# Two of eight row pairs multiplied plainly during the mix, six by Strassen's algorithm

## The edit

Pairs 2 and 4 are no longer multiplied by Strassen's algorithm. Each of their four output blocks (D11, D21, D12, D22) is 24 matmuls on the raw weight blocks, run between the tiles of the mix; VectorE adds the bias and parks it in place of the tile's y, and masks it and adds x later. The other six pairs go by Strassen's algorithm, in the order 6, 7, 0, 1, 3, 5; of their products only P1 and P2 of pair 6 are multiplied beside the mix's last scores. All four raw weight blocks now are split during the mix, and T1 to T4 are written over the raw blocks. The sums S1 to S4 begin after the last even tile is lowered.

```
-PAIR_ORDER = [2, 4, 5, 6, 7, 0, 1, 3]
+PLAIN = [2, 4]
+PAIR_ORDER = [6, 7, 0, 1, 3, 5]
+PRODUCTS = [("P1", 6), ("P2", 6), ("P1", 7), ("P2", 7), ("P5", 6), ("P5", 7), ("P6", 6), ("P6", 7), ("P1", 0), ("P2", 0)]
+PRODUCTS += [(p, s) for p in ("P7", "P4", "P3") for s in (6, 7)]
+for _s, _t in ((0, 1), (1, 3), (3, 5)):
+    PRODUCTS += [("P5", _s), ("P1", _t), ("P6", _s), ("P2", _t), ("P7", _s), ("P4", _s), ("P3", _s)]
+PRODUCTS += [(p, 5) for p in ("P5", "P6", "P7", "P4", "P3")]
...
+        for total, place in (("T1", "B11"), ("T3", "B12"), ("T2", "B22"), ("T4", "B21")):
+            w_raw[total] = w_raw[place]
...
-                if i == 6:
+                if i == 7:
+                    sp.wait_ge(assign_ready, 1)
                     load_w("B21")
+                if i == 8:
+                    load_w("B12")
                 if i == 9:
-                    load_w("B12")
-                if i == 11:
+                    sp.wait_ge(bias_spread, 4)
                     load_w("B22")
...
+                if i == 8:
+                    act.wait_ge(w_loaded["B12"], 16)
+                    round_w("B12")
+                    act.wait_ge(w_loaded["B22"], 16)
+                    round_w("B22")
                 upper(i)
...
+            def park(b, s):
+                dve.wait_ge(plain_done, PARKED_AT[b, s])
+                columns = rows_of(b, s)[1]
+                dve.tensor_tensor(parked(b, s), plain_bank(b, s)[:, :], ffn_bias[:, columns], ALU.add).then_inc(parked_ready, 1)
+
+            def finish_parked(b, s):
...
+                dve.scalar_tensor_tensor(out=bits(at), in0=bits(at), scalar=query_bits[:, i:i + 1], in1=row_bits[:, columns],
+                                         op0=ALU.bitwise_and, op1=ALU.bitwise_and).then_inc(masked, 1)
...
+                dve.tensor_tensor(at, at, x_parked[:, :], ALU.add).then_inc(added, 1)
...
+                if i == 12:
+                    park("D11", 4)
+                    diff_w("T2", "B22", "T1", 0, [w_diff["T3"], w_split["B22"]])
+                    park("D21", 4)
+                    diff_w("T2", "B22", "T1", 1, [w_diff["T3"], w_split["B22"]])
                 add_cond_bias(i)
                 centre(n)
+                if i == 8:
+                    split_w("B12", 0)
+                    split_w("B12", 1)
+                    dve.wait_ge(ffn_b_loaded[0], 16)
+                    park("D11", 2)
+                    split_w("B22", 0)
+                    split_w("B22", 1)
+                    park("D21", 2)
+                if i == 12:
+                    diff_w("T4", "B21", "T2", 0, [w_split["B21"]])
+                    find_hits(n)
+                    diff_w("T4", "B21", "T2", 1, [w_split["B21"]])
+                    park("D12", 4)
                 add_cond_bias(i + 1)
...
+            def plain_product(b, s):
+                k, column = b[1] == "2", b[2]
+                if s == PLAIN[0]:
+                    for row in "12":
+                        pe.wait_ge(w_split[f"B{row}{column}"], 2)
+                if PARKED_AT[b, s] <= 2:
+                    pe.wait_ge(bias_kept, 4)
+                else:
+                    pe.wait_ge(parked_ready, PARKED_AT[b, s] - 2)
+                a_hi, a_lo = y_hi[s % 2][:, k, :, :], y_lo[s % 2][:, k, :, :]
+                for c in range(FC):
+                    b_hi, b_lo = (parts[f"B{c // HC + 1}{column}"][:, c % HC, :] for parts in (w_hi, w_lo))
+                    for m, (a, w) in enumerate(((a_hi, b_hi), (a_hi, b_lo), (a_lo, b_hi))):
+                        mm = pe.matmul(plain_bank(b, s)[:, :], a[:, c, :], w, start=(c == 0 and m == 0), stop=(c == FC - 1 and m == 2))
+                mm.then_inc(plain_done, 1)
...
-                    if i in (8, 12, 14):
-                        whole_product("P2", i // 2 - 2)
+                    if i in (8, 12):
+                        plain_product("D12", i // 2 - 2)
+                        plain_product("D22", i // 2 - 2)
...
-                    if i in (7, 11, 13):
-                        whole_product("P1", i // 2 - 1)
+                    if i in (7, 11):
+                        plain_product("D11", i // 2 - 1)
+                        plain_product("D21", i // 2 - 1)
```

More of the change, by code:

```diff
@@ L56 @@
 SPLIT_AT = {product: n for n, product in enumerate(SPLITS)}
[L62 to L75, removed]
+TAKEN = [("B2", 6), ("C11", 6), ("B2", 7), ("C11", 7), ("W5", 6), ("EV", 6), ("X", 6), ("W5", 7), ("EV", 7), ("X", 7),
+         ("B2", 0), ("C11", 0), ("EU", 6), ("C22", 6), ("EU", 7), ("C22", 7), ("Q4", 6), ("C21", 6), ("Q4", 7), ("C21", 7),
+         ("C12", 6), ("C12", 7)]
+FINISHED = [("C11", 6), ("C11", 7), ("D11", 2), ("C11", 0), ("D12", 2), ("C22", 6), ("C22", 7), ("C21", 6), ("C21", 7),
+            ("C12", 6), ("C12", 7)]
+PARKED_LATE = {0: [("D21", 2), ("D22", 2)], 1: [("D11", 4), ("D12", 4)], 3: [("D21", 4), ("D22", 4)]}
+for _s, _t in ((0, 1), (1, 3), (3, 5)):
+    TAKEN += [("W5", _s), ("EV", _s), ("X", _s), ("B2", _t), ("C11", _t), ("EU", _s), ("C22", _s), ("Q4", _s), ("C21", _s),
+              ("C12", _s)]
+    FINISHED += [PARKED_LATE[_s][0], ("C11", _t), ("C22", _s), ("C21", _s), PARKED_LATE[_s][1], ("C12", _s)]
+TAKEN += [("W5", 5), ("EV", 5), ("X", 5), ("EU", 5), ("C22", 5), ("Q4", 5), ("C21", 5)]
+FINISHED += [("C22", 5), ("C21", 5), ("C12", 5)]
 KEPT_AT = {s: n + 1 for n, s in enumerate(s for p, s in PRODUCTS if p == "P1")}
@@ L80 @@
 BLOCKS = ("C11", "C22", "C21", "C12")
+PLAIN_BLOCKS = ("D11", "D21", "D12", "D22")
 TURN_OF = {}
@@ L84 @@
         TURN_OF[_b, _s] = sum(1 for b, s in TURN_OF if b == _b)
+PLAIN_FINISHED = [(b, s) for b, s in FINISHED if b in PLAIN_BLOCKS]
+PARKED_AT = {(b, s): 4 * m + n + 1 for m, s in enumerate(PLAIN) for n, b in enumerate(PLAIN_BLOCKS)}
 TAKEN_AT = {step: n + 1 for n, step in enumerate(TAKEN)}
@@ L99, in adaln_ffn_kernel @@
     assert C == D and PER * C == P and 2 * K == P and 2 * S == K and R == 2 * O and O == 2 * BANK and FC * P == T
-    assert PAIRS == len(PAIR_ORDER) and len(PRODUCTS) == 7 * PAIRS
+    assert PAIRS == len(PAIR_ORDER) + len(PLAIN) and len(PRODUCTS) == 7 * len(PAIR_ORDER)
     x_rows = x.rearrange("b c t -> (b c) t")
@@ L118, in adaln_ffn_kernel @@
         w_hi, w_lo, w_raw = {}, {}, {}
-        w_hi["B11"], w_lo["B11"] = sb("b11_hi", block_of_w, F32R), sb("b11_lo", block_of_w, F32R)
-        w_hi["B21"], w_lo["B21"] = sb("b21_hi", block_of_w, F32R), sb("b21_lo", block_of_w, F32R)
-        w_raw["B11"], = under(("b11_raw", block_of_w, F32))
-        w_hi["T1"] = sb("t1_hi", block_of_w, F32R)
+        for block_name in ("B11", "B21", "B22"):
+            w_hi[block_name] = sb(f"{block_name}_hi", block_of_w, F32R)
+            w_lo[block_name] = sb(f"{block_name}_lo", block_of_w, F32R)
@@ new lines, in adaln_ffn_kernel @@
+        w_hi["B12"], = under(("b12_hi", block_of_w, F32R))
+        w_hi["T1"] = sb("t1_hi", block_of_w, F32R)
+        w_lo["B12"], = under(("b12_lo", block_of_w, F32R))
+        w_hi["T2"] = sb("t2_hi", block_of_w, F32R)
+        y_hi1, = under(("y_hi1", [P, 2, FC, P], F32R))
+        w_hi["T3"] = sb("t3_hi", block_of_w, F32R)
+        y_lo1, = under(("y_lo1", [P, 2, FC, P], F32R))
+        w_hi["T4"] = sb("t4_hi", block_of_w, F32R)
+        w_raw["B11"], = under(("b11_raw", block_of_w, F32))
@@ L124, in adaln_ffn_kernel @@
+        w_lo["T1"] = sb("t1_lo", block_of_w, F32R)
+        w_raw["B12"], = under(("b12_raw", block_of_w, F32))
+        w_lo["T3"] = sb("t3_lo", block_of_w, F32R)
+        bias_rows, = under(("bias_rows", [2 * S, 4, BANK], F32R))
+        w_raw["B22"], = under(("b22_raw", block_of_w, F32))
+        w_lo["T2"] = sb("t2_lo", block_of_w, F32R)
         assign_i, = under(("assign_i", [K, O], I32))
-        w_raw["T1"], = under(("t1_raw", block_of_w, F32))
-        w_lo["T1"] = sb("t1_lo", block_of_w, F32R)
@@ L154, in adaln_ffn_kernel @@
             ("ones_rows", [P, P], F32R), ("cond_b_sb", [2 * S, D], F32), ("bias_parts", [2 * S, D], F32R), ("one_hot_subj", [2 * S, B], F32))
-        s1_keep = sb("s1_keep", [P, 2, HC, P], F32)
-        more = sb("more", [P, 4, BANK], F32)
+        s1_keep = sb("s1_keep", [P, HC, P], F32)
+        x_parked = sb("x_parked", [P, BANK], F32)
+        cent_parts = sb("cent_parts", [P, FC, 2, K], F32R)
+        hits = sb("hits", [P, TILES, K], BF16)
+        one_hot_assign = sb("one_hot_assign", [K, O], BF16)
         hit_any, = under(("hit_any", [K, P], BF16))
@@ L201, in e1_of, with parked @@
         def e1_of(s):
-            n = PAIR_ORDER.index(s) % 5
-            return late[:, n - 1, :] if 1 <= n <= 3 else more[:, n // 4, :]
+            return late[:, PAIR_ORDER.index(s) % 3, :]
+        def parked(b, s):
+            return flat(y_half(2 * s + (b[1] == "2"), b[2] == "2"))
         def rows_of(block, s):
@@ L329, in store, with load_parked, store_parked @@
                 sp.dma_start(out_rows[rows, columns], home(b, s)).then_inc(stored[b], 16)
+            def load_parked(b, s):
+                turn = PLAIN_FINISHED.index((b, s))
```

(272 more changed lines are left out.)

123 lines of the change are left out of this document (38 added, 85 removed).

## What the kernel has to compute

```
y    = einsum('bct,bcd->bdt', x, w[subjects]) + b[subjects]      # the mix; x is 32 x 64 x 1024, float32
dots = softmax(y @ centroids.T / 0.1); hits = dots > 0.01        # 64 clusters
query_sel = any(hits, axis=1)                                    # a bit for each of 2048 rows
row_sel   = any(hits, axis=0)[assignments]                       # a bit for each of 1024 columns
out  = x + where(query_sel[:, None] & row_sel[None, :], y @ weight.T + bias, 0)
```

## The kernel as it stood

| | |
|---|---|
| time, median of 3 runs | 249.56 us (247.56 to 250.03) |
| the profiled execution, its own time | 247.31 us |
| its span in the trace | 245.5 us |
| mean granted TensorE clock | 0.965 |
| TensorE (PE) busy | 220.2 us, 90% |
| VectorE (DVE) busy | 188.9 us, 77% |
| GpSimd (POOL) busy | 135.5 us, 55% |
| ScalarE (ACT) busy | 74.1 us, 30% |

### Profiler output for the unedited kernel

How to read it: one execution, slowest core, us unless ns; L and a number is a source line. 1 busy time by engine, 2 the same in 40 slices (tenths; PEclk the granted TensorE clock), 3 DMA queues, 4 the chain that set the end, 5 groups by cost and what they waited for, 6 DMA issues and landing times.

```text
span 245.5 us, 3217 instructions
## 1 busy us (share of the span) xinstructions
PE 220.2 (90%) x1140; PEld 186.9 (76%) x1140; DVE 188.9 (77%) x250; ACT 74.1 (30%) x116; POOL 135.5 (55%) x98
## 2 busy tenths in 40 slices
PE   6899865999898996889399999999999999999980
PEld 6789864899797975568278878888888888888870
DVE  7176958269999798999959999975766676949395
ACT  2154482043540627335212222232223222322100
POOL 1433330031845686959625984974975997955200
PEclk9999998999999997979979999999999999999997
DMA  4778999800000100011246445325225134233422
GB/s 136 234 241 313 388 359 331 315 0 4 0 0 3 44 0 0 0 45 43 85 144 207 163 168 165 141 92 170 83 85 164 67 121 120 86 128 132 129 85 85
DMA packets 17184, 31.17 MB, mean 127 GB/s; under 512 B 4176, under 2 KB 4432, under 8 KB 17168
## 3 DMA queue, kind: packets, MB, share of 16 engines
q1 hardware_dynamic: 16560, 29.90, 35.7%
q10 hardware_dynamic: 608, 1.07, 1.6%
HBM read 22.57 MB, written 8.39 MB: 126 GB/s over the span
## 4 chain that ended last, share of the span: by engine, by line
PE 53%; DVE 26%; SPq 7%; issue 6%; DMA 4%; ACT 3%; DVEq 0%
PE bank L944 49%; DVE t_lo L651 6%; SPq L270 3%; DMA mix_w<-cond_w_dram 3%; PE bank L875 3%; DVE y_all L634 3%; DVE y_lo L388 2%; DVE t_raw L661 2%; ACT y_hi L495 2%; SPq L266 2%; SPq L258 2%; DVE b_raw L661 1%; DVE hits L646 1%; DMA subj_i<-subjects_dram 1%; DVE bank L688 1%
## 5 line engine op out<-in xcount | busy, mean ns | idle before, releaser
L409 POOL TENSOR_TENSOR y_lo<-y_all,y_hi 128x512 fp32r<-128x512 f32 x40 | 57.1, 1428 | 37.8 <-ACT y_hi L578 37.4
L944 PE MATMUL bank<-t_hi,y_hi 128*128 128x512 f32 x128 | 52.4, 410 | 5.2 <-DVE t_lo L651 5.2
L944 PE MATMUL bank<-t_lo,y_hi 128*128 128x512 f32 x128 | 51.7, 404 | 0.0
L944 PE MATMUL bank<-t_hi,y_lo 128*128 128x512 f32 x128 | 51.5, 403 | 0.0
L578 ACT ACTIVATE y_hi<-y_all 128x512 fp32r<-128x512 f32 x40 | 25.3, 633 | 74.7 <-PE bank L944 74.7
L388 POOL TENSOR_TENSOR y_lo<-y_all,y_hi 128x1024 fp32r<-128x1024 f32 x8 | 19.1, 2393 | 48.4 <-ACT y_hi L495 48.4
L944 PE MATMUL bank<-b_hi,y_hi 128*128 128x512 f32 (+1 forms) x96 | 37.9, 395 | 5.1 <-DVE b_lo L651 4.1
L944 PE MATMUL bank<-b_lo,y_hi 128*128 128x512 f32 (+1 forms) x96 | 37.7, 392 | 0.0
L944 PE MATMUL bank<-b_hi,y_lo 128*128 128x512 f32 (+1 forms) x96 | 37.7, 392 | 0.0
L875 PE MATMUL bank<-mix_w,y_all 128*128 128x128 f32 x256 | 34.4, 291 | 3.4 <-issue 1.8
L875 PEld LDWEIGHTS bank<-mix_w,y_all 128*128 128x128 f32 x256 | 33.0, 206 | 5.4 <-issue 3.0
(11 more groups left out here) (96 smaller groups left out, 302.5 us busy)
## 6 DMA issues: line engine op xcount, KB each, us to landing
y_all<-x_dram SPq DMA_DIRECT2D x15, 512.0 KB, 5.9
y_all<-x_dram SPq DMA_DIRECT2D x26, 256.0 KB, 3.1
out_dram<-y_all SPq DMA_DIRECT2D x23, 256.0 KB, 2.1
b_raw<-ffn_w_dram SPq DMA_DIRECT2D x4, 1024.0 KB, 7.0
mix_w<-x_dram SPq DMA_DIRECT2D x8, 256.0 KB, 2.6
out_dram<-mix_w SPq DMA_DIRECT2D x8, 256.0 KB, 2.0
mix_w<-cond_w_dram SPq DMA_DIRECT2D x32, 16.0 KB, 4.3
cond_bias<-ffn_b_dram ACTq DMA_DIRECT2D x2, 256.0 KB, 6.5
```

The source lines that it names most:

```text
L409: pool.tensor_tensor(lo, left_source(product), hi.bitcast(F32), ALU.subtract).then_inc(left_lo, 1)
L944: mm = pe.matmul(bank[:, columns], a[:, c, :], b[:, c, columns], start=(c == 0 and m == 0), stop=(c == HC - 1 and m == 2))
```

## Measured

Slower: a run takes 3.9% more time than it did.

| | before | after |
|---|---|---|
| time, median | 249.31 us (247.56 to 250.03, 4 runs) | 258.89 us (257.97 to 258.93, 4 runs) |
| ratio | | 1.039 (95% interval 1.033 to 1.045) |
| profiled execution, its own time | 247.31 us | 258.92 us |
| its span | 245.5 us | 257.1 us |
| mean granted TensorE clock | 0.965 | 0.950 |

What follows compares the result with a forecast made beforehand. TensorE was taken to bound the end, taking turns with VectorE before. Gains of 13.0 us (9.8, 2.5, 0.7) against costs of 15.3 (5.5, 2.3, 5.5, 2) gave +2.3 on 249.56, rounded down to 251.3 us; range 245 to 257.

Steps and rivals of the forecast that it cites:

- The other way out that the forecast named: Whole kernel: splits ahead of need or hidden, end at full clock, only 5.5 against 13 us, about 244 us; over 1% faster 0.27.
- 24 more matmuls at 0.227 us, 5.5 us: TensorE's work: 672 matmuls in products become 696 in products and plain blocks, costing 5.5 us.
- The end is a run of matmuls without a pause: From 143 us before the change: one TensorE run of 396 matmuls in 90.04 us, 0.227 us each.
- First plain block, which needs two weight blocks split, 2.3 us later: Mix, first plain block: needs B11 and B21 split, not B11 alone; one pair of splits more, 2.28 us.
- The wait for the splits of B12 and B22, 5.5 us: Mix, third plain block: VectorE splits B12 and B22 only after tile 8's bias addition; TensorE idle 5.5 us.
- The wait of 2 us before the second plain pair: Mix, before the second plain pair: TensorE waits about 2 us for the lowered tile 9.
- TensorE's 9.8 us of idle time between 60 and 130 us: Mix, 60 to 130 us: TensorE's idle 1.8, 2.0, 2.2 and 3.8 us can pay for added work, 9.8 us gained.
- 2.5 us of slow clock given back: From 80 to 130 us: TensorE's clock of 0.89 to 0.91, half of its cost given back, 2.5 us.
- One VectorE addition less at the end, 0.7 us: End of the kernel: the last pair's order saves one VectorE addition, 0.7 us.

## Review

### Why the prediction was wrong

The forecast was 251.3 us, in a range of 245 to 257, most likely slower by over 1%; measured were 258.89 us against 249.31. The direction was right, the size was not, and the time lies outside the range. The other way out that the forecast named, about 244 us, was also mis-added: 5.5 us against 13 us on 249.56 us gives 242.1 us.

**The main cause of the slowdown is shown:** two plain blocks at a time hold TensorE for 11 us at a stretch, and VectorE and ScalarE, whose programs run in order, stood behind an instruction that waited for TensorE while the work that TensorE needed next lay right behind it. With two such pieces moved ahead, the splits of B12 and B22 and the exponentials, the changed kernel took 246.46 us, 12.4 us less, and was 1.0% faster than the one before (0.990, 0.987 to 0.994). With the splits moved alone it took 251.43 us, with the exponentials moved alone 256.03 us. Beside that stand the 24 more matmuls, which cost 5.3 us (253.57 us without them).

- **24 more matmuls at 0.227 us, 5.5 us: right.** Leaving them out gave 5.3 us, and 5.4 us with the waits removed. The Trainium skill ("TensorE: Matmul & The Clock Gate", Wait — 56ns, not 53.3ns?) puts matmuls of 512 columns 215.7 ns apart at the full clock and 426.7 ns at half; the trace shows 0.227 us and 0.427 us, so at half clock it agrees, and at full clock the measured step is 5% longer.
- **The end is a run of matmuls without a pause: right.** From 150 us to its last matmul TensorE waited nowhere, and cutting some 10 us out of VectorE's work there moved TensorE's end by 0.5 us.
- **First plain block, which needs two weight blocks split, 2.3 us later: right in size.** It began at 41.26 us where the first product had begun at 39.56, 1.7 us.
- **The wait for the splits of B12 and B22, 5.5 us: right mechanism, too small.** The wait was 6.4 us, and the two blocks behind it took 12.93 us where they took 10.98 us once the wait was gone, 1.95 us more, which the forecast had left out. Moving the splits took 7.5 us off.
- **The wait of 2 us before the second plain pair: too large.** It was 0.8 us.
- **The step that failed: TensorE's 9.8 us of idle time between 60 and 130 us, taken as given back in full.** TensorE's waits in that stretch before the change (total us, times, longest):

```profile
PE bank L944 <- DVE t_lo L651: 5.2, 2, 3.8
PE ps_score L905 <- ACT scores_t L501: 2.8, 2, 2.0
PE bank L944 <- DVE more L703: 1.0, 1, 1.0
PE ps_score L996 <- DVE hit_any L799: 0.8, 1, 0.8
```

  The waits for a weight split, a kept sum and the cluster bits (7.1 us) did go. Those for scores that ScalarE had not yet copied out did not: from 2.8 us they grew to 6.2 us, 4.5 us at 116.7 us and 1.7 us at 135.1 us. So 3.6 us were given back, not 9.8. Behind the mix of tiles 8 and 12, ScalarE's rounding of the tile had waited for one product of 12 matmuls (2.8 us at tile 8); it now waits for two plain blocks (11 us). The exponentials behind the rounding of tile 12 made VectorE stand for 10.3 us, so that it added tile 13's bias only at 116.7 us; the copy of the scores stood behind that tile's rounding and a rounding of T1, and came at 120.8 us. The forecast went through VectorE's program and named no step of ScalarE's. The Trainium skill ("PSUM — Partial Sum Buffer", Engine vs sequencer instructions) says that ScalarE, VectorE and GpSimd take their queues strictly first in, first out; the trace agrees: an exponential of 0.50 us, its input there since 101.4 us, began at 112.3 us, after a rounding before which ScalarE had stood idle for 22.45 us. The second wait, of 1.7 us, is of the same kind with another instruction in front: the copy stood behind a rounding of a left sum, for which ScalarE waited 4.04 us until GpSimd had made the sum. It was still there with both moves (2.2 us).

```profile
135.83 0.63 ACT L593 ACTIVATE y_hi<-s_keep 128x512 fp32r<-128x512 f32 x1 [4.04 <-POOL s_keep L438]
136.37 0.36 ACT L518 ACTIVATE scores_t<-ps_score_t 128x256 f32<-128x256 f32 x1
```

- **2.5 us of slow clock given back: too large.** From the first product to its last matmul, waits taken out, TensorE worked for 189.2 us before and 193.9 us after, 4.6 us more, where 24 more matmuls at 0.227 us are 5.5 us; so about 0.8 us came back. The clock was better where the forecast looked for it (100 to 120 us: 0.91 before, 1.00 after) and worse earlier (60 to 80 us: 1.00 before and 0.83 after; 30 to 45 us: 0.89 and 0.72). The mean granted clock fell from 0.965 to 0.950, but it also counts the waits: in the one from 57.24 to 63.61 us it was 0.76 while TensorE did nothing.
- **One VectorE addition less at the end, 0.7 us: the lag grew instead.** VectorE's work over the last 95 us of TensorE's rose from 69.5 to 90.2 us, mostly for the masking of the parked blocks and the addition of x, and its lag behind the last matmul rose from 4.4 to 6.1 us. With that work cut to 32 columns the kernel took 256.71 us, 2.2 us less.

Laid out in spans, from the forecast's +2.3 us to the measured +11.6: the waits for ScalarE's scores +6.2, the lag at the end +2.4 (+1.7 where -0.7 was forecast), the clock +1.7 (0.8 given back where 2.5 was forecast), the later start of the first plain block and the waits for splits and tile 9 together -0.9 (-0.6, +0.9, -1.2). That makes 11.7, which is the measured 11.6 but for rounding. What TensorE's wait of 7.4 us before the first plain block would give back was not tried; 4.1 us of it were there before the change.

### What to carry to other kernels

When long pieces of work are put into one engine's queue, walk through every other engine's program for the first instruction that waits for them, and ask what stands behind it: here splits whose inputs were ready by 43 us ran from 58 us on, and 0.5 us of exponentials held up two engines. Count a wait of TensorE by its length and also by the matmuls at half clock behind it (here 6.4 us and 1.95 us). Read what the clock cost from the spacing of the matmuls and not from its mean over the span, which counts waits too. An idle time that a change seems to fill is only gained if nothing in the new order opens another; a change that adds work on the engine that sets the time (5.4 us here) can still win, here by 1%, once the queues are in the right order.

### What the runs showed of the hardware

- Behind a wait of 7.4 us the first 13 plain matmuls came 0.427 us apart, the rate of the 1.2 GHz level, and the following ones 0.227 us apart (2.4 GHz level); TensorE had worked without a pause from the first of them. The timeline of the changed kernel:

```profile
46.09 0.63 PE L981 MATMUL bank<-B_hi,y_lo 128*128 128x512 f32 x1
46.52 0.60 PE L981 MATMUL bank<-B_hi,y_hi 128*128 128x512 f32 x1
46.94 0.40 PE L981 MATMUL bank<-B_lo,y_hi 128*128 128x512 f32 x1
47.18 0.40 PE L981 MATMUL bank<-B_hi,y_lo 128*128 128x512 f32 x1
```

- The slow clock does not follow every wait in the same way. Behind the 4.5 us wait, in which the granted clock was 1.00 (116.7 to 121.2 us), the 16 mix matmuls from 121.88 us on took 3.27 us, where 16 such matmuls at 98.06 us took 1.78 us. Before the change, behind a wait of 4.1 us, the second to fourth matmul still came 0.23 us apart, and those from the sixth on 0.43 us. Behind the wait of 1.7 us, to 136.8 us, no matmul was slow.
- VectorE's operations on two SBUF tensors took longer where GpSimd was busy. In the changed kernel's groups by form (count, busy us, mean ns) the masking in PSUM and in SBUF, and the same subtraction early (GpSimd idle) and late:

```profile
L721 DVE SCALAR_TENSOR_TENSOR bank<-bank,query_bits,cond_bias 128x512 int32<-128x512 int32 x23 | 17.4, 758 | 0.8
L665 DVE TENSOR_TENSOR t_lo<-b_raw,t_hi 128x1024 fp32r<-128x1024 f32 x8 | 14.2, 1771 | 0.0
L714 DVE TENSOR_TENSOR y_all<-y_all,x_parked 128x512 f32<-128x512 f32 x8 | 11.9, 1482 | 0.8
L710 DVE SCALAR_TENSOR_TENSOR y_all<-y_all,query_bits,cond_bias 128x512 int32<-128x512 int32 x8 | 10.5, 1310 | 0.0
L665 DVE TENSOR_TENSOR B_lo<-b_raw,B_hi 128x1024 fp32r<-128x1024 f32 x6 | 7.0, 1217 | 0.0
```

A mask of 512 columns took 0.76 us with its data in PSUM and 1.31 us in SBUF, the addition of x 0.69 us (with one operand in PSUM) and 1.48 us. Parking a block in SBUF thus cost 22.4 us of VectorE for eight blocks, where the same operations at the PSUM times would be 8 x (0.76 + 0.69) = 11.6 us. The single instructions point to GpSimd: of the eight additions seven ran beside a GpSimd instruction and took 1.59 to 1.60 us, and the one that ran with GpSimd idle, at 240.18 us, took 0.69 us. In the kernel with 32 of 512 columns seven took 1.09 to 1.29 us beside GpSimd and one 0.19 us without it. So about 0.9 us or a little more was added whatever the size, which looks like waiting for GpSimd and not like slower work. The masks varied more: one of them took 0.76 us beside GpSimd. That it is GpSimd stays an inference from this coincidence; no run took it away.
